# Separate load orders for a tile's rows, first weights and second weights, with reordered step lists, in a fused attention and expert kernel

**Profile.** One profiled execution on the slowest core, in us unless ns is written; L12 is line 12 of the kernel. 1 busy time (PEld: TensorE's weight loads), 2 busy tenths in 40 slices (PEclk: granted clock), 3 DMA queues, 4 the chain that ended last, 5 costly groups with the idle time before them and its releaser, 6 DMA issues.

```text
span 2735.9 us, 62967 instructions
## 1 busy us (share of the span) xinstructions
PE 2434.0 (89%) x19692; PEld 1899.6 (69%) x19692; DVE 1616.2 (59%) x4054; ACT 1163.4 (43%) x2242; POOL 1043.0 (38%) x1196
## 2 busy tenths in 40 slices
PE   3979999999999998999999999999998778788876
PEld 2846666666666666677777777777776567677776
DVE  2347888888888888766666766666665211110110
ACT  1223344434434443455555555555555223323332
POOL 1112333333333333344444444444443344444444
PEclk9669999999999999999999999999999789989998
DMA  6511312231232224354444444454433356756673
GB/s 106 168 21 29 50 30 34 38 49 30 34 49 37 34 35 59 104 114 112 112 110 111 108 105 102 97 111 112 110 94 97 94 158 186 193 162 189 167 196 101
DMA packets 251812, 263.21 MB, mean 96 GB/s; under 512 B 36156, under 2 KB 231464, under 8 KB 251752
## 3 DMA queue, kind: packets, MB, share of 16 engines
q1 hardware_dynamic: 214888, 230.18, 35.2%
q0 software_dynamic: 36864, 32.27, 6.6%
HBM read 212.43 MB, written 52.83 MB: 97 GB/s over the span
## 4 chain that ended last, share of the span: by engine, by line
PE 67%; issue 10%; DVE 9%; DMA 5%; ACT 3%; POOL 3%; SPq 2%; DVEq 0%; ACTq 0%; POOLq 0%
PE PS L1545 43%; PE PS L1700 7%; PE PS L1689 5%; DMA B2t<-in_L_ffn_b 4%; PE PS L1616 3%; DVE rsi L1248 3%; PE PS L1666 3%; DVE MX L1236 2%; PE PS L1739 1%; PE PS L1675 1%; ACT XE L966 1%; POOL tmp L733 1%; POOL tmp L734 1%; PE PS L1577 1%; ACT pool L946 1%
## 5 line engine op out<-in xcount | busy, mean ns | idle before, releaser
L1236 DVE TENSOR_REDUCE MX<-PS 108x2 f32<-108x648 f32 x576 | 456.5, 823 | 66.4 <-PE PS L1666 61.8
L796 POOL DMA_INDIRECT out<-big,tokn x192 | 303.4, 1580 | 480.0 <-DVE big L1385 324.7
L946 ACT ACTIVATE pool<-PS 108x648 f32<-108x648 f32 x576 | 383.6, 713 | 192.8 <-PE PS L1689 167.0
L1545 PE MATMUL PS<-WB,big 128*128 128x192 f32 x2304 | 432.8, 345 | 2.8 <-ACT big L975 2.8
L1545 PE MATMUL PS<-XE,WF 128*128 128x256 f16 x2880 | 370.2, 283 | 58.8 <-ACT XE L966 46.5
L975 ACT ACTIVATE big<-PS,WF 128x256 f32<-128x256 f32 x576 | 241.3, 470 | 404.7 <-PE PS L1545 403.0
L1545 PEld LDWEIGHTS PS<-WB,big 128*128 128x128 f32 x2304 | 401.3, 203 | 15.6 <-issue 6.6
L1545 PEld LDWEIGHTS PS<-XE,WF 128*128 128x128 f16 x2880 | 278.8, 101 | 132.4 <-ACT big L975 42.2
L1385 DVE SCALAR_TENSOR_TENSOR big<-PS,grow,GB 128x192 f32<-128x192 f32 x192 | 71.1, 412 | 459.3 <-PE PS L1545 459.3
L774 POOL DMA_INDIRECT xbuf<-XR,DST x192 | 190.5, 992 | 255.8 <-issue 216.0
L1248 DVE RECIPROCAL rsi<-rsi 128x324 f32<-128x324 f32 x96 | 209.1, 2178 | 3.3
(11 more groups left out here) (209 smaller groups left out, 4142.4 us busy)
## 6 DMA issues: line engine op xcount, KB each, us to landing
WF<-w1p SPq DMA_DIRECT2D x96, 771.5 KB
WB<-in_L_ffn_W SPq DMA_DIRECT2D x96, 576.0 KB
ximg<-in_x SPq DMA_DIRECT2D x96, 196.0 KB
XtR<-xbuf SPq DMA_DIRECT2D x96, 196.0 KB
ximg<-in_x SPq DMA_DIRECT2D x96, 195.1 KB
B2t<-in_L_ffn_b SPq DMA_DIRECT2D x96, 96.0 KB
out<-R SPq DMA_DIRECT2D x32, 243.0 KB
w1p<-WF SPq DMA_DIRECT2D x8, 768.0 KB, 6.3
```

The lines of the kernel that those rows point to most:

```text
L796: nc.gpsimd.indirect_dma_start(rows_out, bass.IndirectOffsetOnAxis(ap=tokn[:, i, s_:s_ + 1], axis=0), Yt[:, i, s_, :], None, bounds_check= ...
L946: nc.scalar.activation(Pr[:, at:at + 2, :], pair(("st", p))[0:TP, :, 0:T], ACT.Exp, scale=SCALE2).then_inc(S["ex"], 1)
L1236: nc.vector.tensor_reduce(MX[:, qt, g, 64 * jj:64 * jj + 64:32], pair(("s", p))[0:TP, :, 0:T], AX.X, ALU.max).then_inc(S["mx"], 1)
L1545: last = nc.tensor.matmul(out_ap, lhsT, rhs, start=(i == 0), stop=(i == len(products) - 1))
```

**Old kernel.**

| | before |
|---|---|
| time, median of 3 runs (lowest to highest) | 2734.13 us (2730.55 to 2734.61) |
| the profiled execution: time, span | 2737.74 us, 2735.9 us |
| TensorE: matmul busy, weight load busy | 2434.0 us (89%), 1899.6 us (69%) |
| VectorE, ScalarE, GpSimd busy | 1616.2 (59%), 1163.4 (43%), 1043.0 us (38%) |
| moved by DMA, mean rate | 263.21 MB, 96 GB/s |

**Computes.**

```python
h = tok(x, W, b)                                   # 196 patches of 16 x 16 x 3, to 192 columns
h = jnp.concatenate([h, txt], axis=1)              # 324 rows per batch, 32 batches
h = h + attn(layernorm(h), Wq, Wk, Wv)             # one causal head, rotary q and k
y = layernorm(h)
y = y + proj(softmax(q @ k.T * hd ** -0.5) @ v)    # 12 heads, from layernorm(y) * w + b
xn2 = layernorm(y) * norm2_w + norm2_b
logits = xn2 @ w_gate
top_vals, top_idx = jax.lax.top_k(logits, 2)
gates = softmax(top_vals)
for e in range(8):                                 # hidden width 768
    y = y + gates_full[:, e] * (gelu(xn2 @ W1[e] + b1[e]) @ W2[e] + b2[e])
out = h + y
```

**Patch.** The order `load` is split into three, each with its own signal. `load_rows` (step `lr`) waits for the transpose and for the gate step that reads the rows, `load_up` (step `lu`) for the tile's last gelu and the gate step, and `load_down` (step `ld`) for the second product and the bias term. Each reader waits for the part that it reads. Both lists with tiles, and their PSUM banks, are new: in TILES the transpose of slot 1 stands ahead of the second unit of slot 0, and other products stand between each transpose and its first product; in BOTH nearly all steps move by some places. The list ATTEND, all arithmetic and all sizes of transfers stay.

```diff
--- before.py
+++ after.py
@@ -74,12 +74,12 @@
     mx=18, sums=3, inv=3, no=3, x1=1, cx=1, ch=1, var3=1, n3=1, logit=1, hot=1, tin=1, gt2=1, pos2=1, bstep=BACK_STEPS,
     rr=1, eps3=1, is3=1, xl=1, scat=96)
 EXPERT = dict(
-    tin0=64, tin1=64, tin2=64, gm=PER_TURN, gs=PER_TURN, gb=PER_TURN, ad0=32, ad1=32, ad2=32,
+    rows0=16, rows1=16, rows2=16, up0=16, up1=16, up2=16, down0=32, down1=32, down2=32, gm=PER_TURN, gs=PER_TURN, gb=PER_TURN, ad0=32, ad1=32, ad2=32,
     x_full=PER_TURN, w1=3 * PER_TURN, o_full=PER_TURN, x_evac=PER_TURN, gelu=3 * PER_TURN, y_done=PER_TURN)
 PER = FRONT | BACK | EXPERT
 FROM_ZERO = ("scat", "ad0", "ad1", "ad2")
 AHEAD = dict(
-    SP=("xin", "text", "keep", "tin0", "tin1", "tin2"),
+    SP=("xin", "text", "keep", "rows0", "rows1", "rows2", "up0", "up1", "up2", "down0", "down1", "down2"),
     PE=("emb", "tr1", "qk1", "v1", "s1", "p1t", "pv1", "tr2", "qk2", "v2", "s", "mt", "st", "pv", "pj", "tr3", "gate",
         "pos", "x_full", "w1", "o_full"),
     ACT=("tr1h", "v1e", "e1", "p1e", "tr2h", "qkh", "v2e", "nm", "ex", "xm", "xh", "th", "x_evac", "gelu"),
@@ -126,57 +126,58 @@
 }
 
 BOTH_STEPS = [
-    ("X", 0), ("emb",), ("gm", 0), ("he",), ("xe", 0), ("text",), ("s", 0), ("s", 1), ("W1", 0, 0), ("mx", 0),
-    ("s", 2), ("ge", 0, 0), ("mx", 1), ("st0",), ("mx", 2), ("is0",), ("pj",), ("W1", 0, 1), ("x1",), ("s", 3),
-    ("n0",), ("mx", 3), ("s", 4), ("s", 5), ("ge", 0, 1), ("mx", 4), ("W1", 0, 2), ("mx", 5), ("tr1",), ("s", 6),
-    ("gm", 1), ("ge", 0, 2), ("s", 7), ("tr1h",), ("mx", 6), ("st3",), ("W2", 0, 0), ("gb", 0), ("mx", 7), ("mt", 0),
...
+    ("X", 0), ("emb",), ("s", 0), ("xe", 0), ("gm", 0), ("he",), ("s", 1), ("text",), ("st0",), ("mx", 0),
+    ("W1", 0, 0), ("is0",), ("ge", 0, 0), ("pj",), ("mx", 1), ("n0",), ("W1", 0, 1), ("s", 2), ("x1",), ("s", 3),
+    ("ge", 0, 1), ("s", 4), ("mx", 2), ("W1", 0, 2), ("mx", 3), ("mx", 4), ("st3",), ("ge", 0, 2), ("s", 5), ("tr1",),
+    ("tr1h",), ("mx", 5), ("gb", 0), ("W2", 0, 0), ("s", 6), ("gm", 1), ("lr", 0), ("tr1l",), ("s", 7), ("mx", 6),
...
+    ("W2", 2, 1), ("tr2h",), ("ld", 1), ("ex", 15), ("st", 16), ("tr2l",), ("th",), ("st", 17), ("hb",), ("qk2", 0),
+    ("yv", 2), ("lu", 1), ("ex", 16), ("ad", 2), ("ex", 17), ("xf",), ("ld", 2), ("qkh", 0), ("gt2",), ("qk2", 1),
+    ("pv", 2), ("qkl", 0), ("qkh", 1), ("v2",), ("scat",), ("qkl", 1), ("qk2", 2), ("no", 2), ("qkh", 2), ("lu", 2),
+    ("qkl", 2), ("v2e",),
...
 TILE_STEPS = [
-    ("gm", 0), ("gb", 0), ("W1", 0, 0), ("ge", 0, 0), ("W1", 0, 1), ("ge", 0, 1), ("W1", 0, 2), ("ge", 0, 2),
-    ("X", 1), ("xe", 1), ("W1", 1, 0), ("ge", 1, 0), ("gm", 1), ("gb", 1), ("W2", 0, 0), ("W2", 0, 1), ("yv", 0),
-    ("ld", 0), ("ad", 0), ("W1", 1, 1), ("ge", 1, 1), ("W1", 1, 2), ("ge", 1, 2), ("gm", 2), ("gb", 2), ("X", 2),
-    ("xe", 2), ("W1", 2, 0), ("ge", 2, 0), ("W1", 2, 1), ("ge", 2, 1), ("W1", 2, 2), ("ge", 2, 2), ("W2", 1, 0),
-    ("W2", 1, 1), ("yv", 1), ("ld", 1), ("ad", 1), ("X", 0), ("xe", 0), ("W2", 2, 0), ("W2", 2, 1), ("yv", 2),
-    ("ld", 2), ("ad", 2),
+    ("gm", 0), ("gb", 0), ("lr", 0), ("W1", 0, 0), ("ge", 0, 0), ("X", 1), ("xe", 1), ("gm", 1), ("gb", 1), ("lr", 1),
+    ("W1", 0, 1), ("ge", 0, 1), ("W1", 0, 2), ("ge", 0, 2), ("lu", 0), ("W1", 1, 0), ("ge", 1, 0), ("X", 2),
+    ("xe", 2), ("W1", 1, 1), ("ge", 1, 1), ("W2", 0, 0), ("W2", 0, 1), ("yv", 0), ("ld", 0), ("ad", 0), ("gm", 2),
+    ("gb", 2), ("lr", 2), ("W1", 1, 2), ("ge", 1, 2), ("lu", 1), ("W1", 2, 0), ("ge", 2, 0), ("X", 0), ("xe", 0),
+    ("W1", 2, 1), ("ge", 2, 1), ("W1", 2, 2), ("ge", 2, 2), ("lu", 2), ("W2", 1, 0), ("W2", 1, 1), ("yv", 1),
+    ("ld", 1), ("ad", 1), ("W2", 2, 0), ("W2", 2, 1), ("yv", 2), ("ld", 2), ("ad", 2),
 ]
 
 TILE_BANKS = {
...
@@ -189,7 +190,7 @@
             "p1t", "p1e", "pv1", "h1", "st1", "is1", "n1", "xf", "hb", "tr2", "tr2h", "tr2l", "qk2", "qkh", "qkl", "v2",
             "v2e", "xin", "text"}
 IN_BACK = {"s", "mx", "mt", "nm", "st", "ex", "pv", "no", "cx", "ch"}
-IN_EXPERT = {"X", "xe", "W1", "ge", "W2", "yv", "ad", "ld", "gm", "gb"}
+IN_EXPERT = {"X", "xe", "W1", "ge", "W2", "yv", "ad", "lr", "lu", "ld", "gm", "gb"}
 
 
 def part(step):
@@ -559,20 +560,33 @@
                 apart(sp)
                 sp.dma_start(out[number(b)].rearrange("(t p) d -> p t d", p=TP), R[:, :, :]).then_inc(S["keep"], 16)
 
-            def load(m, i):
+            def load_rows(m, i):
+                sp.wait_ge(S["x_full"], due("x_full", m - 1, i + 1))
+                apart(sp)
+                sp.wait_ge(S["gm"], due("gm", m - 1, i + 1))
+                apart(sp)
+                row = sp.value_load(tab[0:1, 1, bass.ds(local(m, i), 1)], min_val=0, max_val=TRASH)
+                sp.dma_start(XtR[:, i, :, :], xbuf[bass.ds(row, TILE), :].rearrange("(s p) n -> p s n", p=128)
+                             ).then_inc(S[f"rows{i}"], 16)
+
+            def load_up(m, i):
+                sp.wait_ge(S["gelu"], due("gelu", m - 1, 3 * i + 3))
+                apart(sp)
+                sp.wait_ge(S["gm"], due("gm", m - 1, i + 1))
+                apart(sp)
+                e = sp.value_load(tab[0:1, 0, bass.ds(local(m, i), 1)], min_val=0, max_val=E - 1)
+                sp.dma_start(WF1[:, i, :], w1p[bass.ds(e, 1), :, :].rearrange("a p n -> (a p) n")
+                             ).then_inc(S[f"up{i}"], 16)
+
+            def load_down(m, i):
                 sp.wait_ge(S["o_full"], due("o_full", m - 1, i + 1))
                 apart(sp)
                 sp.wait_ge(S["gb"], due("gb", m - 1, i + 1))
                 apart(sp)
                 e = sp.value_load(tab[0:1, 0, bass.ds(local(m, i), 1)], min_val=0, max_val=E - 1)
-                row = sp.value_load(tab[0:1, 1, bass.ds(local(m, i), 1)], min_val=0, max_val=TRASH)
-                sp.dma_start(XtR[:, i, :, :], xbuf[bass.ds(row, TILE), :].rearrange("(s p) n -> p s n", p=128)
-                             ).then_inc(S[f"tin{i}"], 16)
-                sp.dma_start(WF1[:, i, :], w1p[bass.ds(e, 1), :, :].rearrange("a p n -> (a p) n")
-                             ).then_inc(S[f"tin{i}"], 16)
                 sp.dma_start(WB2[:, i, :, :], w2[bass.ds(e, 1), :, :].rearrange("a (c p) n -> p (a c) n", p=128)
-                             ).then_inc(S[f"tin{i}"], 16)
-                sp.dma_start(B2t[:, i, :], b2[bass.ds(e, 1), :].to_broadcast([128, D])).then_inc(S[f"tin{i}"], 16)
+                             ).then_inc(S[f"down{i}"], 16)
+                sp.dma_start(B2t[:, i, :], b2[bass.ds(e, 1), :].to_broadcast([128, D])).then_inc(S[f"down{i}"], 16)
 
             def pads(g):
                 sp.wait_ge(tab_set, g + 1)
@@ -601,13 +615,19 @@
                         if begin is not None:
                             pads(begin)
                             for i in range(PER_TURN):
-                                load(GR * begin, i)
+                                load_rows(GR * begin, i)
+                                load_up(GR * begin, i)
+                                load_down(GR * begin, i)
                     elif step[0] == "text":
                         text(item)
                     elif step[0] == "keep":
                         keep(item)
+                    elif step[0] == "lr" and not turn.last:
+                        load_rows(item + 1, step[1])
+                    elif step[0] == "lu" and not turn.last:
+                        load_up(item + 1, step[1])
                     elif step[0] == "ld" and not turn.last:
-                        load(item + 1, step[1])
+                        load_down(item + 1, step[1])
 
             one_ahead(sp, "SP")
             sp.dma_start(cst[:, :], const).then_inc(k_in, 16)
@@ -777,6 +797,7 @@
 
             def gb(m, i):
                 pool.wait_ge(S["gm"], due("gm", m, i + 1))
+                pool.wait_ge(S[f"down{i}"], due(f"down{i}", m, 32))
                 before = (m, i - 2) if i >= 2 else (m - 1, i + 1)
                 pool.wait_ge(S["y_done"], due("y_done", before[0], before[1] + 1))
                 apart(pool)
@@ -1347,7 +1368,9 @@
                 nc.vector.memset(tge[:, :, 0:1], 1.0)
                 if g:
                     for i in range(PER_TURN):
-                        dve.wait_ge(S[f"tin{i}"], due(f"tin{i}", GR * g - 1, 64))
+                        dve.wait_ge(S[f"rows{i}"], due(f"rows{i}", GR * g - 1, 16))
+                        dve.wait_ge(S[f"up{i}"], due(f"up{i}", GR * g - 1, 16))
+                        dve.wait_ge(S[f"down{i}"], due(f"down{i}", GR * g - 1, 32))
                     dve.wait_ge(pad_out, 16 * (E * g + 1))
                 nc.vector.tensor_copy(tpad[:, :], carry[0:1, :])
                 tab_done(nc.vector.tensor_tensor(count, carry[:, :], base, ALU.subtract))
@@ -1387,7 +1410,8 @@
                 last.then_inc(S["y_done"], 1)
 
             def gm(m, i):
-                dve.wait_ge(S[f"tin{i}"], due(f"tin{i}", m, 64))
+                dve.wait_ge(S[f"rows{i}"], due(f"rows{i}", m, 16))
```

(5 more changed lines are left out.)

**Effect.** The kernel now needs 2.7% less time.

| | before | after |
|---|---|---|
| time, median | 2732.34 us (4 runs, 2728.86 to 2734.61) | 2656.3 us (4 runs, 2650.78 to 2668.14) |
| ratio to before, 95% interval | | 0.9729 (0.9689 to 0.9768) |
| span of the profiled execution | 2735.9 us | 2666.3 us |

A forecast was written before the change was run, and what follows sets the result against it. The prediction bounded a tile-only turn by TensorE's work (24.7 us) and three serial additions (28.4 us), taking 27.6. Saving 2.7 us in each of 17 turns, 46 us, gave 2734 - 46 = 2688 us, range 2655 to 2728.

The forecast's parts named there:

- The waits for loads go: In turns with tiles alone, ordering rows and first weights ahead takes away TensorE's waits for a tile's load, 55.8 us.
- The floor of TensorE's work: In turns with tiles alone, TensorE's own work bounds a turn from below at 24.7 us, against 30.3 us before.
- The waits for XE go: In turns with tiles alone, other products between a transpose and its first product take away the XE waits, 38.9 us.
- The serial additions limit the turn: Three scattered additions in series, 8 to 9 us a link, keep a tile-only turn at 24.7 to 28.4 us; 27.6 taken.
- The first stage: While experts run beside attention, TensorE is busy 1013 of 1070 us; no change, give or take 10 us.
- The sum: Whole kernel: 2.7 us less in each of 17 tile-only turns, 46 us, gives 2734 - 46 = 2688 us.

**Why the prediction was right, and where it was off.**

**The main cause.** In the 17 turns that hold tiles alone, TensorE waited at a transpose for a load whose four transfers shared one signal, 55.8 us in all, though the transpose reads only the rows, which land before the bias: with a late order and separate signals the rows landed 5.7 us after their order (median), and the bias, ordered 1.6 us later, 6.2 us after its own. Freeing the readers from the part that lands last is what made the kernel faster. With one late order as before and only the signals separate, the kernel took 2660.9 us against 2734.6, ratio 0.9729 (0.9713 to 0.9745), which is the ratio of the whole change, 0.9729 (0.9689 to 0.9768). That kernel has the new shared list as well, but the gain lies in its turns with tiles alone, which took 450.6 us against 529.3. With early orders and a transpose that still waits for all parts it took 2665.1 us, ratio 0.9763 (0.9722 to 0.9803): then only the second weights and bias are still under way, and they are in when the transpose comes (the bias landed 4.0 us after its order, median, and only the first transpose of the stage waited). The two halves of the change do the same work twice.

**The waits for loads go: right, though the new limit brings others.** The prediction held that ordering the parts ahead and waiting for each alone takes away the 55.8 us. In the turns with tiles alone the kernel with a late order and separate signals waited for a load once, 5.6 us as the stage began. The changed kernel waited 13.1 us for rows, nearly all of it as the stage began, and 26.1 us for first weights, behind the new limit below, since a slot's loads wait for its gate step, and that for an addition; with the additions no longer in series the waits for first weights were gone. The Trainium skill, "DMA: Bandwidth & Descriptors", Rules for kernel authors, says to issue a transfer early, compute, and wait on its semaphore late. The traces agree, with 2665.1 us, and show that a semaphore per reader does as much as the early issue, with 2660.9 us.

**The floor of TensorE's work, 24.7 us a turn: too high, though the forecast did not rest on it.** It was the lower bound for a turn, worked out as 187.8 busy us of 230, at the granted clock of 0.91 of that stretch. The slower clock was itself a product of the waits. In the kernel before, after a stop for a load at 2511.99 us, 10 first products take 2.31 us and 24 second ones 5.58 us; after a turn's other products the same 24 take 4.12:

```profile
2502.59 4.12 PE L1545 MATMUL PS<-WB,big 128*128 128x192 f32 x24
2506.55 3.44 PE L1545 MATMUL PS<-XE,WF 128*128 128x256 f16 x30
2511.99 0.72 PE L1739 MATMUL PS<-id,XtR 128*128 128x128 f16 x6 [2.00 <-DMA B2t<-in_L_ffn_b]
2513.77 2.31 PE L1545 MATMUL PS<-XE,WF 128*128 128x256 f16 x10 [1.06 <-ACT XE L966]
2515.88 5.58 PE L1545 MATMUL PS<-WB,big 128*128 128x192 f32 x24
```

The same place by stretches, with the granted clock, 0.50 and 0.71, ahead of the last two numbers:

```profile
2513.50:2516.00 2.50, 2.23 (x11) 1.68 (x12) 0.00 (x0) 0.14 (x1) 2.19 (x3) 0.50 1.06 352
2516.00:2521.00 5.00, 5.00 (x24) 5.00 (x24) 0.00 (x0) 0.84 (x2) 3.33 (x5) 0.71 0.34 47
```

The kernel with old order, late orders and separate signals shows the same place without the stop for a load:

```profile
2461.50 0.50 PE L1744 MATMUL PS<-id,XtR 128*128 128x128 f16 x6
2463.47 1.26 PE L1550 MATMUL PS<-XE,WF 128*128 128x256 f16 x10 [1.47 <-ACT XE L968]
2464.57 4.07 PE L1550 MATMUL PS<-WB,big 128*128 128x192 f32 x24
...
2240.00:2600.00 360.00, 320.40 (x2515) 299.17 (x2514) 48.06 (x205) 135.03 (x291) 192.39 (x166) 1.00 0.78 215
```

It waits 1.47 us for XE there and stays at the upper of the clock's two levels, 2.4 GHz; before, the ten products behind the stop for the load ran at the lower one, 1.2 GHz (2.31 us against 1.26), and the 24 behind them partly. Its turn of 25.9 us adds up from before's 30.4: 3.4 us less waiting for loads (55.8 us in 16.2 turns), 0.5 us more for XE (2.9 against 2.4), and the 1.6 us that are left are work done at the full clock (by the stretches TensorE's busy time a turn fell by about as much, from 25.0 to 23.1 us). The Trainium skill, "TensorE: Matmul & The Clock Gate", HAM oscillation, describes this: products that follow a wait for a transfer start throttled, so a wait costs more than its own length. The traces agree, with stops of 2.00 and 1.06 us ahead of the slow products, and 5.58 us against 4.07 for the same 24 matmuls. The true floor is lower than 24.7: with neither the waits nor the additions in the way a turn took 22.6 us.

**The waits for XE go: right, and worth nothing so far.** The new order of the tile turns takes them away (38.9 us before, no such wait in the stage after). But with the loads split the kernel took 2659.2 us with the old order of those turns and 2656.3 with the new one, well inside the intervals. The new order also needs the separate signals: with a transpose that waits for all parts, and the orders grouped by tile, it took 2805.9 us, ratio 1.027 (1.0228 to 1.0311).

**The serial additions limit the turn: right, with the wrong pick inside the bounds; this is the term of the sum that was mis-sized.** The prediction had a link (one tile's two issues and their landing, after which the next tile's may start) at 9.5 us, expected 8 to 9 once loads are spread out, and then took a turn of 27.6 us. Where an addition waited for the one before, a link took 9.7 us before the change (mean of 16) and 8.64 us after it, and the turn is three of them, 25.8 us; three times the middle of its own estimate would have been 25.5. With the additions of two slots sent to arrays of their own, the same bytes moved and the sum of the arrays left out, the changed kernel took 2613.0 us with a turn of 22.6 us. The same edit did nothing to the kernel before (2731.6 us, ratio 0.9989, 0.9969 to 1.0009), and nothing to the split kernel with the old order (2662.7 us). So the additions became the limit by this change, and they hide what the new order would give: 2613.0 us beside 2662.7 with the old one, both with the chain broken. The Trainium skill, "DMA: Bandwidth & Descriptors", Rules for kernel authors, says that an accumulate reads its destination and writes it later, so that another write to the same bytes in between is lost, and that one has to wait for the earlier transfer's semaphore. By that rule the links have to stand in series; no run here tried overlapping additions to the same array.

**The first stage: no change within 10 us, right in its sum and by luck.** The prediction looked at the shared turns alone. In the two traces all that stands ahead of the turns with tiles alone became 8 us longer, from two effects against each other that it did not have. The new shared list also runs the first two turns, in which the setup of the weights is woven in by position. There it costs 13 us: with the old list in these two turns alone the kernel took 2643.1 us instead of 2656.3. The shared turns themselves became 9 us shorter, at the ends of their stage; no run put their list back. Without the loss at the start the time would have been under the low end of the range, 2655 us: that it lies inside is owed to this miss. In the changed kernel's trace TensorE stops for 7.37 us in the setup, for staged weights, and runs at a granted clock of 0.60 from 100 to 200 us, against 0.66 before. Which moved step causes this was not isolated.

**The sum.** 17 turns, each 4.6 us shorter, give 78 us, which the stage shows (77.9 us between the two traces); 13 to 16 us more at the start and 9 less in the shared turns leave 71 to 74, beside 76 between the medians. The forecast of 46 us was 2.7 us a turn. The missing 1.9 us a turn is the link taken at 9.2 us (27.6 / 3) instead of 8.6.

**What to carry to other kernels.**

When a load of several transfers bounds an engine, look at which part its first reader needs. One signal for all makes it wait for the slowest part, and either separate signals or ordering the slow part's neighbours ahead can take the wait away; try the cheaper of the two first. Then ask what is next in line before a reorder is judged: here the waits of the old order for XE and the serial additions each held the turn at 25.8 or 25.9 us, and taking away only one of them gained nothing. A list that also drives the start should be timed there by itself.

**What the hardware showed that was not expected.**

- A stop of TensorE of a few us cost about half as much again in slower products after it: 1.6 us a turn beside 3.4 us of waits for loads, at granted clocks of 0.91 before and 1.00 with separate signals.
- The DMA engines were not near their limit at 179 GB/s and a busy share of 0.65; with the chain broken the same kinds of transfers ran at 229 GB/s and 0.86 with no wait of TensorE.
- The scattered additions took 2.7 to 8.6 us from issue to landing (median 5.2) in the turns with tiles alone after the change, at a DMA share of 0.79, and 2.7 to 8.2 us (median 6.9) before it, at a share of 0.65.
